# Second cross attention: edges of the selection stage reordered, exponentials between score copies, odd steps' context products ahead of their scores

## The diff under test

The exponentials of set n - 1 both stand in step n, behind the copies of chunk 3 and of chunk 6. In odd steps the four context groups stand ahead of the scores, on TensorE, ScalarE and SyncE; in even steps they stay between the chunks. The query product stands ahead of the scores. GpSimd makes the sum of (NP - 2, head 1), which VectorE made; VectorE adds the last set by halves of the keys, and the transposes wait for the half that they read. The statistics of the first two token blocks are made ahead of those of the other six. `SC[0]` is a tile that outlives the stage, and the weights of the next stage (`x1c`) are loaded into it once the last set that uses it is selected, not at the start of the next stage.

```diff
...
 
-        def stage_x1a(c, x1a):
+        def stage_x1a(c, x1a, S0, t_x1c):
             w = x1a[1]
...
             K1, MRT = OV[:, 0:NK], OV[:, NK:NK + NK // 2].bitcast(BF16)
-            SC = [sbt(c, f"SC{i}", [128, 2, NK]) for i in range(2)]
+            SC = [two(S0[:, :]), sbt(c, "SC1", [128, 2, NK])[:, :, :]]
             PM = [sbt(c, f"PM{i}", [128, NK]) for i in range(3)]
...
 
-                return p == NP - 1 or p == NP - 2 and h == 1
-
-            def summed(p):
-                return (V if by_vector(p, 1) else G).at(("sum", p, 1))
+                return p == NP - 1
+
+            def summed(p, k):
+                return V.at(("sum", p, 1, k)) if by_vector(p, 1) else G.at(("sum", p, 1))
 
...
                         e.wait_ge(*sg.at(k))
-                    if g == 0:
-                        e.wait_ge(*summed(2 * m + 1))
+                    if g % 4 == 0:
+                        e.wait_ge(*summed(2 * m + 1, g // 4))
                     for i in range(4):
...
                         turn(m, g)
+                    if nb_ is not None:
+                        q_product(nb_)
+                    if n % 2 == 1:
+                        for g in gs:
+                            product(m, g)
+                            if g < 6:
+                                turn(m, g + 2)
                     for ch in range(8):
...
                             keys["tensor"](e, *rekeyed(n, ch))
-                        if ch == 0 and nb_ is not None:
-                            q_product(nb_)
-                        if m is not None and ch in (1, 3, 5, 7):
+                        if m is not None and n % 2 == 0 and ch in (1, 3, 5, 7):
                             i = ch // 2
...
                     if i >= 3:
-                        e.wait_ge(*(V if by_vector(*divmod(i - 3, 2)) else G).at(("sum", *divmod(i - 3, 2))))
+                        e.wait_ge(*G.at(("sum", *divmod(i - 3, 2))))
                     e.wait_ge(*V.at(("nm", p, h)))
...
                     m, gs = context(n)
-                    if 0 <= n - 2 < NP:
-                        weigh(n - 2, 1)
                     if nb_ is not None:
                         q_turned(nb_)
-                    if m is not None:
-                        turned(m, gs[0])
-                        turned(m, gs[1])
+                    for g in gs[0:2 if n % 2 == 0 else 4]:
+                        turned(m, g)
+                    if nb_ is not None:
+                        q_copy(nb_)
+                    if m is not None and gs[3] == 7:
+                        done(m)
                     for ch in range(8):
...
                             copy(n, ch)
-                        if ch == 1 and nb_ is not None:
-                            q_copy(nb_)
                         if n % 4 == 3 and rekeyed(n, ch):
                             keys["scalar"](e, *rekeyed(n, ch))
-                        if m is not None and ch in (3, 5):
+                        if m is not None and n % 2 == 0 and ch in (3, 5):
                             turned(m, gs[2 + (ch - 3) // 2])
-                    if 0 <= n - 1 < NP:
-                        weigh(n - 1, 0)
-                    if m is not None and gs[3] == 7:
-                        done(m)
+                        if ch in (3, 6) and 0 <= n - 1 < NP:
+                            weigh(n - 1, ch // 6)
 
...
                         e.wait_ge(*M.at(("xt", b - 1)))
-                    else:
-                        e.wait_ge(*G.at("rs"))
+                    e.wait_ge(*G.at(("rs", min(b, 1))))
                     for k in range(2):
...
 
-                def add(p, h):
-                    sm, acc = SM[p % 3], ACC[place(p)[1]]
-                    rc = sm[:, h, REC:REC + 1]
-                    e.wait_ge(*V.now())
-                    e.tensor_scalar(rc, sm[:, h, SUM:SUM + 1], 4.0, None, ALU.mult).then_inc(*V.up())
-                    e.wait_ge(*V.now())
-                    e.reciprocal(rc, rc).then_inc(*V.up())
-                    e.wait_ge(*V.now())
-                    if h == 1 and p == NP - 2:
-                        e.wait_ge(*G.at(("sum", p, 0)))
-                    e.scalar_tensor_tensor(acc[:, :], PM[(2 * p + h) % 3][:, :], rc, acc[:, :], ALU.mult, ALU.add).then_inc(*V.up(("sum", p, h)))
-
+                def add():
+
+                    p = NP - 1
+                    sm, acc = SM[p % 3], ACC[1]
+                    for h in range(2):
+                        rc = sm[:, h, REC:REC + 1]
+                        e.wait_ge(*V.at(("sel", p, h)))
+                        e.tensor_scalar(rc, sm[:, h, SUM:SUM + 1], 4.0, None, ALU.mult).then_inc(*V.up())
+                        e.wait_ge(*V.now())
+                        e.reciprocal(rc, rc).then_inc(*V.up())
+                    e.wait_ge(*G.at(("sum", p - 1, 1)))
+                    for k in range(2):
+                        part = slice(k * NK // 2, (k + 1) * NK // 2)
+                        for h in range(2):
+                            e.wait_ge(*V.now())
+                            e.scalar_tensor_tensor(acc[:, part], PM[(2 * p + h) % 3][:, part], sm[:, h, REC:REC + 1], acc[:, part], ALU.mult, ALU.add).then_inc(*V.up(("sum", p, h, k)))
+
+                def stats(n, a0, a1):
+                    for a in range(a0, a1):
+                        e.bn_stats(BST[:, a, :], X[:, a, :]).then_inc(*QV.up())
+                    e.wait_ge(*QV.now())
+                    for a in range(a0, a1):
+                        e.bn_aggr(MV[:, a, :], BST[:, a, :]).then_inc(*QV.up())
+                    e.wait_ge(*QV.now())
+                    e.tensor_scalar(RSD[:, a0:a1], MV[:, a0:a1, 1], 1e-5, None, ALU.add).then_inc(*QV.up(("ve", n)))
+
+                stats(0, 0, 2)
+                e.memset(ON1[:, :], 1.0).then_inc(*QV.up())
+                e.memset(ONB[:, :], 1.0).then_inc(*QV.up("ones"))
+                q_norm(0)
+                mask(0)
                 e.wait_ge(*LM1.at("m1"))
                 e.tensor_copy(M1F[:, :], M1U[:, :]).then_inc(*QV.up("m1"))
-                for a in range(2 * NB):
-                    e.bn_stats(BST[:, a, :], X[:, a, :]).then_inc(*QV.up())
-                e.wait_ge(*QV.now())
-                for a in range(2 * NB):
-                    e.bn_aggr(MV[:, a, :], BST[:, a, :]).then_inc(*QV.up())
-                e.wait_ge(*QV.now())
-                e.tensor_scalar(RSD[:, :], MV[:, :, 1], 1e-5, None, ALU.add).then_inc(*QV.up("ve"))
-                e.memset(ON1[:, :], 1.0).then_inc(*QV.up())
-                e.memset(ONB[:, :], 1.0).then_inc(*QV.up("ones"))
-                mask(0)
-                q_norm(0)
+                stats(1, 2, 2 * NB)
                 for n in range(NP + 4):
...
                             top(n - 1, h)
-                    if n == NP:
-                        add(NP - 2, 1)
-                    elif n == NP + 1:
-                        add(NP - 1, 0)
-                        add(NP - 1, 1)
+                    if n == NP + 1:
+                        add()
 
...
                 e.memset(NG1[:, :], -1.0).then_inc(*GI.up())
-                e.wait_ge(*QV.at("ve"))
-                e.tensor_tensor(RSD[:, :], RSD[:, :], cst["nhalf"][:, 0:1].broadcast_to([128, 2 * NB]), ALU.pow).then_inc(*G.up("rs"))
+                for n, a0, a1 in ((0, 0, 2), (1, 2, 2 * NB)):
+                    e.wait_ge(*QV.at(("ve", n)))
+                    e.tensor_tensor(RSD[:, a0:a1], RSD[:, a0:a1], cst["nhalf"][:, 0:1].broadcast_to([128, a1 - a0]), ALU.pow).then_inc(*G.up(("rs", n)))
                 for p in range(NP):
...
                     m, gs = context(n)
-                    for g in gs[0:2]:
+                    for g in gs[0:2 if n % 2 == 0 else 4]:
                         context_in(m, g)
...
                             keys["sync"](e, *rekeyed(n, ch))
-                        if m is not None and ch in (2, 4):
+                        if m is not None and n % 2 == 0 and ch in (2, 4):
                             context_in(m, gs[1 + ch // 2])
...
                         load(e, "x1b", OV[:, 0:spec["x1b"][0]], LB)
+                    if n == NP + 1:
+                        e.wait_ge(*V.at(("sel", NP - 2, 1)))
+                        load(e, "x1c", t_x1c, LC1)
 
...
 
-        def stage_x1b(c, late):
+        def stage_x1b(c, late, w2):
             w = dict(pack(c, "x1b", OV)[1])
-            t_x1c, w2 = pack(c, "x1c")
             w.update(w2)
...
                     nb[nm, i] = sbt(c, f"{nm}{i}", sh)[:, :, :]
-            M, V, S, G, LC1 = sig("x1b_product"), sig("x1b_vector"), sig("x1b_copy"), sig("x1b_pool"), dsig("w_x1c")
+            M, V, S, G = sig("x1b_product"), sig("x1b_vector"), sig("x1b_copy"), sig("x1b_pool")
             order = woven([14] * NB)
...
             def scalar(e):
-                e.wait_ge(*LC1.at("x1c"))
                 for b, s in order:
...
                     elif s == 8:
+                        if b == 0:
+                            e.wait_ge(*LC1.at("x1c"))
```

(9 more changed lines are left out.)

## The computation

```python
Q = (x_text @ Wq).reshape(Bb, Tt, H, DH)
K = (x_vision @ Wk).reshape(Bb, Gg, H, DH)
scores = jnp.einsum('bthd,bghd->bhtg', Q, K) / np.sqrt(DH).astype(np.float32)
scores = jnp.where(vision_mask[:, None, None, :], scores, -jnp.inf)
topv, topi = jax.lax.top_k(scores, K_TOP)
probs = jax.nn.softmax(topv, axis=-1)
attn = jnp.zeros_like(scores).at[bi, hi, ti, topi].set(probs)
attn_mean = attn.mean(axis=1)
V = x_vision @ Wv
c_t = jnp.einsum('btg,bgd->btd', attn_mean, V)
c_t = c_t * text_mask[..., None]
x = layernorm(x_text, g_norm_in, b_norm_in)
scale_in, shift_in = jnp.split(c_t @ W_film_in + b_film_in, 2, axis=-1)
```

## The kernel as it stood

| | before |
|---|---|
| median of 3 runs | 2296.13 us (2283.33 to 2299.6) |
| the profiled execution | 2294.3 us, its span 2292.5 us |
| PE busy | 1842.2 us (80%) |
| DVE busy | 1236.7 us (54%) |
| ACT busy | 1027.5 us (45%) |
| POOL busy | 746.3 us (33%) |
| first and last selecting pass start at | 1308.0 and 1850.7 us |

### Profiler output for the unedited kernel

How to read it: one execution, slowest core, us unless ns; L and a number is a source line. 1 busy time by engine, 2 the same in 40 slices (tenths; PEclk the granted TensorE clock), 3 DMA queues, 4 the chain that set the end, 5 groups by cost and what they waited for, 6 DMA issues and landing times. The chain is left out here.

```text
span 2292.5 us, 34831 instructions
## 1 busy us (share of the span) xinstructions
PE 1842.2 (80%) x13676; PEld 1130.4 (49%) x13676; DVE 1236.7 (54%) x3075; ACT 1027.5 (45%) x1381; POOL 746.3 (33%) x665
## 2 busy tenths in 40 slices
PE   5879999998999998898678778687787557976675
PEld 2434544454455445565566235454554344755553
DVE  5142333323232201636783688988887856536575
ACT  1357667656765783211311445555545320113452
POOL 6244335414332400000200085786766601110000
PEclk7989999999999999999588557787876678988897
DMA  6656556664754430000300002131221322000000
GB/s 141 127 100 114 110 125 110 124 125 98 124 119 112 68 89 1 2 1 2 121 1 13 1 22 82 49 94 40 84 63 46 108 84 94 1 1 1 1 5 15
DMA packets 78046, 150.01 MB, mean 65 GB/s; under 512 B 15464, under 2 KB 63144, under 8 KB 71464
## 3 DMA queue, kind: packets, MB, share of 16 engines
q1 hardware_dynamic: 64304, 101.80, 15.9%
q0 software_dynamic: 12768, 42.59, 12.3%
q10 hardware_dynamic: 792, 3.17, 0.4%
HBM read 93.59 MB, written 2.62 MB: 42 GB/s over the span
## 5 line engine op out<-in xcount | busy, mean ns | idle before, releaser
L571 ACT ACTIVATE P<-R 128x1024 f32<-128x1024 f32 x512 | 507.0, 1026 | 218.8 <-PE R L112 183.3
L112 PE MATMUL R<-QS,KST 100*128 100x256 bf16 x2048 | 296.0, 276 | 64.2 <-ACT P L571 56.1
L112 PEld LDWEIGHTS R<-QS,KST 100*128 100x128 bf16 x2048 | 169.8, 98 | 227.9 <-ACT P L571 124.4
L116 ACT ACTIVATE SC<-R 128x1024 f32<-128x1024 f32 x128 | 129.5, 1023 | 211.1 <-DVE PM L1708 109.2
L1666 DVE MAX8 CA<-SC 128x8 f32<-128x128 f32 x1024 | 203.2, 276 | 15.7 <-ACT SC L116 14.8
L200 POOL TENSOR_TENSOR LNrs<-LNve,pk_const 128x2 f32<-128x2 f32 x36 | 25.3, 703 | 536.2 <-DVE LNve L196 536.1
L112 PE MATMUL R<-OV,QT 32*128 32x512 f32 x512 | 190.3, 831 | 0.0
L1781 POOL TENSOR_TENSOR ACC<-ACC,PM 128x4096 f32<-128x4096 f32 x21 | 186.1, 8863 | 1.8
L1708 DVE SCALAR_TENSOR_TENSOR PM<-SC,T,PM 128x4096 f32<-128x4096 f32 x32 | 147.6, 4648 | 63.8 <-ACT AT L116 49.7
L789 POOL DMA_DIRECT2D KST<-OV x300 | 144.5, 490 | 71.2 <-PE R L112 55.1
L112 PE MATMUL R<-P,VP 128*32 128x256 f32 x2304 | 154.8, 385 | 1.5 <-ACT P L571 1.3
(11 more groups left out here) (360 smaller groups left out, 3347.4 us busy)
## 6 DMA issues: line engine op xcount, KB each, us to landing
KST<-OV POOLq DMA_DIRECT2D x276, 128.0 KB, 11.0
CT<-in_ctxP SPq DMA_DIRECT2D x40, 768.0 KB, 5.0
CN<-in_ctxn SPq DMA_DIRECT2D x64, 384.0 KB, 3.5
CT<-in_ctxT SPq DMA_DIRECT2D x64, 192.0 KB, 2.8
KST<-OV SPq DMA_DIRECT2D x84, 128.0 KB, 10.3
KST<-in_ctxP ACTq DMA_DIRECT2D x4, 768.0 KB, 9.5
QS<-x_q POOLq DMA_DIRECT2D x24, 128.0 KB, 5.2
pk_a<-in_pk_a SPq DMA_DIRECT2D x1, 3014.0 KB, 16.8
```

The source lines that it names most:

```text
L112: return e.matmul(o, l, r, start=st, stop=sp, skip_group_check=True)
L116: return e.activation(o, i, ACT.Copy)
L571: e.activation(P[(32 * p + k0) % 3][:, :], ring.at(("s", p, k0))[:, :], ACT.Exp).then_inc(*EX.up((p, k0)))
```

## Timing with the edit

| | before | after |
|---|---|---|
| median | 2297.86 us (2283.33 to 2303.83, 4 runs) | 2235.76 us (2233.98 to 2238.23, 4 runs) |
| profiled span | 2292.5 us | 2234.0 us |
| DVE busy | 1236.7 us (54%) | 1245.4 us (56%) |
| POOL busy | 746.3 us (33%) | 759.8 us (34%) |

What follows compares the result with a forecast made beforehand. VectorE was taken as nearly the limit, idling mostly for ScalarE's late exponentials. Gains of 47 + 4.5 + 4.5 + 8.5 + 2 = 66 us, less some 6, gave 2236 us, range 2215 to 2265 us.

Steps and rivals of the forecast that it cites:

- The strongest rival: Scoring steps: 3.6 us exponentials between copies hold TensorE's score buffers, adding 58 us, ending about 2298 us; within 1% got 0.07.
- VectorE idle ahead of the passes: Scoring steps, 1308 to 1850 us: of 63.8 us VectorE idle ahead of 31 selecting passes, about 47 us come back.
- The second exponential: Each scoring step: put behind the seventh score copy, a set's second exponential ends about 7 us sooner.
- 6 us taken off for GpSimd's sums: Scoring steps: GpSimd's sums, 8.9 us for one addition, come late for the earlier exponentials in some steps, costing some 6 us.
- 4.5 us for the addition that leaves VectorE: Last scoring step at the stage's end: one addition leaves VectorE, saving 4.5 us.
- Context products of odd steps: Odd scoring steps: these products move into time in which TensorE waits for the passes; no separate gain was given.
- Start, 2 us expected: Start of the stage: two blocks' statistics ahead of the first queries shorten it, which may give 2 us.
- Last sum by halves: End of the stage: the last sum is handed over by halves, saving 4.5 us.
- The weights' transfer off the chain: Next stage's weights: early load takes nearly all of a 9.95 us transfer off the chain, about 8.5 us.

## Looking back

### Why the prediction came out where it did

The forecast was 2236 us and the measured median 2235.76 us, and the main cause was named: in the kernel before, VectorE stood idle ahead of its selecting passes because the last exponential of a set came only after all score copies of the step. With only the changes at the stage's two ends (statistics in two parts, last sum by halves, the moved addition and the weights of the next stage) the kernel took 2270.9 us, and with the exponentials between the copies added to them 2240.9; that 30.0 us, 23.1 of it between the first selecting pass and the last, is the largest single gain, and the idle time ahead of the passes fell from 63.8 to 16.5 us in the traces of the kernels before and after. The strongest rival, that the exponentials would hold back TensorE's two score buffers and eat the gain, did not come true: TensorE's waits for score copies over the stage fell from 45.2 us to 26.6, and of VectorE's waits ahead of a pass after the first, one of 2.4 us is left that an exponential ended. It has a small part in it all the same: the last score copy of a step ended 17.7 us behind the preceding pair of passes before and 21.2 after, in the mean. Several steps and terms of the forecast missed, though, in both directions.

- **VectorE idle ahead of the passes, 47 us expected back.** 63.8 - 16.5 = 47.3 us came back. 6.5 of them were the one wait ahead of the first pass (9.38 us before, 2.87 after), and of those only 3.6 us show in the time, since a new wait of 2.87 us, for TensorE's small product that is checked ahead of the pass, stands in front of it.
- **The second exponential, expected to end about 7 us sooner.** It ended 7.2 to 10.5 us behind the last score copy of its step before, and 0.9 us ahead of that copy's end after. Since the copies themselves came later, it ended 20.3 us instead of 25.4 behind the preceding pair of passes, 5.1 us sooner in the mean.
- **6 us taken off for GpSimd's sums coming late for the exponentials.** This step failed, in mechanism and in size. The sums were not late: no exponential of the kernel after waited for GpSimd. A selecting pass that began while GpSimd's 8.9 us addition was running stood still until it ended. Six passes took 7.3 to 7.6 us instead of 4.5, which makes 17.8 us over all 32 passes, against 5.3 in the kernel before with two such passes: 12.5 us given back. With GpSimd's scaling of the second head's exponentials left out (3.7 us a set, and with it a part of the computation), all passes ran at 4.5 us and the kernel took 2218.15 us. The Trainium skill, "SBUF — State Buffer", section "Who interferes with whom", says that a VectorE instruction with two SBUF inputs contends with a GpSimd instruction that reads SBUF; it calls the ports that the two share an exclusive lock, in which issue order decides who blocks. The traces agree: each of these passes ended 4.28 to 4.29 us after the addition, and the candidate search beside the same additions, with one input, took 6.29 us for 32 instructions beside an addition and 3.19 us for 16 beside none, the same 0.2 us each.
- **4.5 us for the addition that leaves VectorE.** With its two small helpers it took 4.9 us before. The stretch from the first pass to the last adds up so: VectorE's waits ahead of the passes and of the small copy in front of them fell from 59.4 to 17.8 us, which is 41.6 less; the addition makes 4.9 less and the longer passes 12.5 more; 34.0 us, and 33.9 were measured.
- **Context products of odd steps.** They stood in the prediction without a term of their own. Added to the changes at the ends alone they bring 20.5 us (2270.9 to 2250.4), 15.2 of them between the first and the last pass; on top of the early exponentials they bring nothing there (508.9 against 508.7 us).
- **Start, 2 us expected.** 5.5 us came between the stage ahead and the first candidates. Before, the queries stood behind a wait of 2.4 us for the text mask and the statistics of all eight blocks, 2.7 us for their first operation alone against 0.75 for two blocks; the two causes were not tried apart.
- **Last sum by halves, 4.5 us expected.** The way from the last pass to the last context fell by 3.1 us, from 32.5 to 29.5, since the early load of the next stage's weights held up a context transfer (8.31 us instead of 3.3). With the load back at the start of the next stage it was 27.5 us, 5.0 less than before.
- **The weights' transfer off the chain, 8.5 us expected of the early load.** 11.3 us came, and the load was not needed for them: with the load back at the start of the next stage and ScalarE's wait left at the first use, the kernel took 2235.36 us against 2235.14 and the next stage began as fast. Before, ScalarE waited for these weights ahead of copies that do not need them.

That the sum met the time within 1 us is luck, because the terms' errors cancel: within the stage's loop and its head 37.5 us came where 45.5 were reckoned; the start, the end and the next stage brought 19.9 where 15 were; the rest, 1.2 us, lies in code that was not changed.

### What to carry to other kernels

Where two engines hand a buffer round a loop, put each operation of the loop at the first place where its input is there and its result is not yet needed; once the engine with the most work had hardly a wait left, a further move on the other engines was worth nothing here, so try such moves one at a time. When a step gets shorter, look at which GpSimd operations will now run into VectorE's two-input instructions: both traces had the collision, and the faster one had it three times as often (six passes against two). Leaving out one GpSimd operation of 3.7 us a set ended it in all six, for 17 us. A wait for weights belongs at their first use: here moving the wait gave 11.3 us, and loading the weights earlier on top of it gave nothing.

### What the hardware showed that I had not expected

The two-input pass of VectorE (4.48 us alone) and GpSimd's 8.9 us addition do not share time: whichever starts first runs on as if alone, and the other waits. The addition took 8.8 to 8.9 us in every case, and each held pass of every trace ended 4.28 to 4.29 us behind it. In the kernel after VectorE's pass took up to 7.56 us behind an addition, and GpSimd's one-column power took 4.72 us instead of 0.55 behind a pass. The profile counts this as busy time, not as waiting: VectorE's busy time rose from 1236.7 to 1245.4 us with the same 3075 instructions. One 2.7 MB load ahead of a small context transfer stretched that transfer to 8.31 us; with the load issued later it took 3.52.
